# A depthwise convolution with a channel gate: boxes in runs of 896 bytes, tap sums in four groups, one more convolution ahead of the gate's sum, and input asked for by ScalarE

## The edit

Four edits. (1) The scratch tensor holds the two blocks of rows interleaved element by element, so that a box comes in one load of 896-byte runs in place of two of 448 bytes: 30 loads of 112 KB in place of 60 of 56 KB. The setup that writes the scratch is adapted (13 small copies in place of 7), and matmul and tap sums read boxes with a step of two elements. (2) The tap sums are taken in four groups of four quads, each once its boxes are there. (3) The convolution of the second quad of a gated half now stands ahead of the gate's matmul. (4) ScalarE, not SyncE, issues the input from quad 18 on, each load after it has evacuated the quad 18 before; the first four residuals are issued together once quad 13 has been convolved.

```diff
-    slides = nc.dram_tensor("slides_scratch", (2, C, ROWS * SLIDE), f32).ap()
+    slides = nc.dram_tensor("slides_scratch", (C, ROWS, 2 * SLIDE), f32).ap()
-        boxes = nc.alloc_sbuf_tensor_at("boxes", [P, PAIRS, 2 * KEPT], f32, offset=room)
+        boxes = nc.alloc_sbuf_tensor_at("boxes", [P, PAIRS, KEPT, 2], f32, offset=room)
...
+        def load_x(eng, i):
+            if i >= NQ:
+                return
+            before = i - XS
+            need(eng, conv_done, 2 * before + 2)
+            if before >= 0 and before // QUADS % 2 == 1:
+                eng.wait_ge(x_summed, 3 * (before // QUADS // 2 * QUADS + before % QUADS) + 2)
+            n, half = i // QUADS // HALVES, i // QUADS % HALVES
+            eng.dma_start(patch(i), blocks[n, half, quad_of(i)]).then_inc(x_loaded[slot(i)], 16)
...
                 for j in range(2):
-                    for rb in range(2):
-                        src = bass.AP(slides.tensor, (rb * C + HC * j + 2 * q) * ROWS * SLIDE,
-                                      [[SLIDE, 2 * ROWS], [ROWS, PW], [1, KEPT]])
-                        sp.dma_start(boxes[:, 2 * q + j, KEPT * rb:KEPT * rb + KEPT], src).then_inc(box_loaded[q], 16)
+                    src = bass.AP(slides.tensor, (HC * j + 2 * q) * ROWS * 2 * SLIDE,
+                                  [[2 * SLIDE, 2 * ROWS], [2 * ROWS, PW], [1, 2 * KEPT]])
+                    sp.dma_start(boxes[:, 2 * q + j].rearrange("p e b -> p (e b)"), src).then_inc(box_loaded[q], 16)
...
             for q in range(2, QUADS):
                 load_box(q)
-                load_x(q + 2)
+                load_x(sp, q + 2)
             for i in range(XS, NQ + QUADS):
-                load_x(i)
-                if i in (XS + 3, XS + 6, XS + 9, XS + 12):
-                    load_res((i - XS) // 3 - 1)
+                if i == 2 * QUADS - 1:
+                    sp.wait_ge(conv_done, 2 * (i - XS) + 2)
+                    for v in range(MAIN - 1):
+                        load_res(v)
...
# ScalarE, at the end of the turn of quad i
                     evacuate(i)
                     if i % 2 == 1:
                         store_out(act, u)
+                load_x(act, i + XS)
...
# VectorE, tables()
-                for q in range(1, QUADS):
-                    dve.wait_ge(box_loaded[q], 64)
                 dve.wait_ge(first_summed, 2 * FIRST)
-                for t in range(2):
-                    reach = BLK if t == 0 else KEPT - BLK
-                    taps = bass.AP(boxes, BLK * t, [[PAIRS * 2 * KEPT, P], [KEPT, 2 * PAIRS], [1, reach]])
-                    nc.vector.reduce_sum(tapsum[:, :, t], taps, axis=AXIS).then_inc(tables_made, 1)
+                for g in range(0, PAIRS, 8):
+                    for q in range(max(g // 2, 1), g // 2 + 4):
+                        dve.wait_ge(box_loaded[q], 32)
+                    for t in range(2):
+                        for rb in range(2):
+                            taps = boxes[:, g:g + 8, BLK * t:min(BLK * t + BLK, KEPT), rb]
+                            nc.vector.reduce_sum(tapsum[:, g:g + 8, rb, t], taps, axis=AXIS
+                                                 ).then_inc(tables_made, 1)
...
# TensorE
                 conv(i, 0, 1)
                 if k % 2 == 1:
+                    conv(i + 1, 0, 1)
                     sum_parts(k // 2 + 1)
-                    conv(i + 1, 0, 1)
                     pe.wait_ge(w2_done, k // 2 + 1)
```

More of the change, by code:

```diff
@@ L89, in conv_se_kernel @@
         ob1 = sb("ob1", [P, 1])
-        tapsum = sb("tapsum", [P, PAIRS * 2, 2])
+        tapsum = sb("tapsum", [P, PAIRS, 2, 2])
         wtap = sb("wtap", [P, R, 4 * PAIRS])
@@ L243, in _ @@
             sp.dma_start(first_raw[0], first[0]).then_inc(first_loaded[0], 16)
[L245 to L253, removed]
             def load_box(q):
@@ L279, in store_slides @@
                     c = slice(HC * h + first, HC * h + end)
-                    sp.dma_start(slides[:, c].rearrange("b c e -> c b e"), stage[c].rearrange("c (b e) -> c b e", b=2)
-                                 ).then_inc(stage_stored[first // 4], 16)
+                    sp.dma_start(slides[c].rearrange("c r e -> c (r e)"), stage[c]).then_inc(stage_stored[first // 4], 16)
             sp.dma_start(first_raw[1], first[1]).then_inc(first_loaded[1], 16)
-            load_x(1)
-            sp.wait_ge(stage_made, KS)
+            load_x(sp, 1)
+            sp.wait_ge(stage_made, 2 * KS - 1)
             store_slides(0, 4)
-            load_x(2)
+            load_x(sp, 2)
             store_slides(4, HC)
             load_box(1)
-            load_x(3)
+            load_x(sp, 3)
             for q in range(2, QUADS):
                 load_box(q)
-                load_x(q + 2)
+                load_x(sp, q + 2)
             for i in range(XS, NQ + QUADS):
-                load_x(i)
-                if i in (XS + 3, XS + 6, XS + 9, XS + 12):
-                    load_res((i - XS) // 3 - 1)
+                if i == 2 * QUADS - 1:
+                    sp.wait_ge(conv_done, 2 * (i - XS) + 2)
+                    for v in range(MAIN - 1):
+                        load_res(v)
                 u = (i - XS - QUADS) // 2
@@ L324, in _ @@
             for k in range(KS):
-                taps = bass.AP(xres, k * SLIDE + (PW - 1) * ROWS, [[MAIN * Z, C], [SLIDE + 1, ROWS], [ROWS, KS]])
-                src = bass.AP(Y, TAPS + k * KS, [[YN, C], [0, ROWS], [1, KS]])
-                nc.gpsimd.tensor_copy(taps, src).then_inc(stage_made, 1)
+                for rb, count in ((0, ROWS - k), (1, k)):
+                    if count:
+                        o = ROWS - k if rb else 0
+                        at = (k + o) % ROWS * 2 * SLIDE + 2 * ((PW - 1) * ROWS + o) + rb
+                        taps = bass.AP(xres, at, [[MAIN * Z, C], [2 * SLIDE + 2, count], [2 * ROWS, KS]])
+                        src = bass.AP(Y, TAPS + k * KS, [[YN, C], [0, count], [1, KS]])
+                        nc.gpsimd.tensor_copy(taps, src).then_inc(stage_made, 1)
             for ap in (ident, dup_x, dup_o):
@@ L372, in _ @@
                 if i == 0:
-                    act.wait_ge(stage_made, KS)
+                    act.wait_ge(stage_made, 2 * KS - 1)
                     act.wait_ge(small_copied, 5)
@@ L393, in first_box @@
                 dve.wait_ge(first_summed, 2 * p + 1)
-                nc.vector.tensor_tensor(boxes[:, p], raw[0], raw[2], ALU.add).then_inc(first_summed, 1)
+                nc.vector.tensor_tensor(boxes[:, p].rearrange("p e b -> p (e b)"), raw[0], raw[2], ALU.add).then_inc(first_summed, 1)
             def z_in(u, hh):
@@ L410, in tables @@
             def tables():
-                for q in range(1, QUADS):
-                    dve.wait_ge(box_loaded[q], 64)
                 dve.wait_ge(first_summed, 2 * FIRST)
-                for t in range(2):
-                    reach = BLK if t == 0 else KEPT - BLK
-                    taps = bass.AP(boxes, BLK * t, [[PAIRS * 2 * KEPT, P], [KEPT, 2 * PAIRS], [1, reach]])
-                    nc.vector.reduce_sum(tapsum[:, :, t], taps, axis=AXIS).then_inc(tables_made, 1)
-                dve.wait_ge(tables_made, 2)
+                for g in range(0, PAIRS, 8):
[6 more added lines that the diff above has]
+                                                 ).then_inc(tables_made, 1)
+                TAPSUMS = 4 * PAIRS // 8
+                dve.wait_ge(tables_made, TAPSUMS)
                 dve.wait_ge(fc1_loaded, 16)
@@ L432, in tables @@
                                         ).then_inc(tables_made, 1)
-                dve.wait_ge(tables_made, 7)
+                dve.wait_ge(tables_made, TAPSUMS + 5)
                 nc.vector.reduce_sum(part[:, :], prod, axis=AXIS).then_inc(tables_made, 1)
-                dve.wait_ge(tables_made, 8)
+                dve.wait_ge(tables_made, TAPSUMS + 6)
                 nc.vector.scalar_tensor_tensor(out=hid_bias[:, :], in0=part[:, :], scalar=1.0 / HALVES, in1=fc1b,
@@ L467, in gate_head @@
                 if n == 1:
-                    dve.wait_ge(tables_made, 11)
+                    dve.wait_ge(tables_made, 4 * PAIRS // 8 + 9)
                 nc.vector.tensor_tensor(prodx[:, :, :], bass.AP(wins, 0, [[8 * QUADS, P], [0, R], [1, 8 * QUADS]]), wtap[:, :, :],
@@ L570, in conv @@
                     elif i < QUADS:
-                        pe.wait_ge(box_loaded[q], 64)
+                        pe.wait_ge(box_loaded[q], 32)
                 for rb in blocks_:
@@ L579, in conv @@
                             for j in range(2):
-                                taps = boxes[at:at + rows, 2 * q + j, KEPT * rb + BLK * t:KEPT * rb + BLK * t + reach]
+                                taps = boxes[at:at + rows, 2 * q + j, BLK * t:BLK * t + reach, rb]
                                 window = bass.AP(xT, xT[at:at + 1].offset + slot(i) * XQ + j * XH + t * KB1 + rb,
@@ L678, in _first @@
     cols = col[:, None] + np.arange(reach)
-    out = np.zeros((2, 2, ROWS, PW, 3, 2, reach, ROWS), np.float32)
```

(3 more changed lines are left out.)

## The program it belongs to

```python
# x: (16, 64, 256, 256) float32
xm = _dwconv(x, w7, b7, 3) + _dwconv(x, w5, b5, 2) + _dwconv(x, w3, b3, 1)   # depthwise 7x7, 5x5, 3x3
y = jnp.mean(xm, axis=(2, 3))
y = jax.nn.relu(y @ fc1_w.T + fc1_b)
y = jax.nn.sigmoid(y @ fc2_w.T + fc2_b)            # one gate for each image and channel
x_se = xm * y[:, :, None, None]
out = jnp.einsum('nchw,oc->nohw', x_se, w1x1[:, :, 0, 0]) + b1x1[None, :, None, None]
return out + x
```

## Baseline

| | before |
|---|---|
| time, median of 3 runs | 411.88 us (410.58 to 412.99) |
| the profiled execution | 410.39 us, span of its slowest core 408.6 us |
| spans of the 8 cores | 404.2 to 408.6 us, granted clock 0.88 to 0.90 |
| TensorE matmul busy | 331.6 us (81%) |
| VectorE busy | 226.7 us (55%) |
| ScalarE busy | 94.6 us (23%) |
| DMA | 109.32 MB, 27778 packets, 10788 of them under 512 B |
| queue of SyncE, of ScalarE | 74.57 MB, 34.30 MB |
| `boxes` loads | 60 of 56 KB, 4.3 us to landing |
| `xT` (input) loads of SyncE | 63 of 561 KB, 14.0 us to landing |
| waits in the chain that ended last | DMA 15%, of it `xT<-in_blocks` 12% |

### Its profile

How to read it: one execution, slowest core, us unless ns; L and a number is a source line. 1 busy time by engine, 2 the same in 40 slices (tenths; PEclk the granted TensorE clock), 3 DMA queues, 4 the chain that set the end, 5 groups by cost and what they waited for, 6 DMA issues and landing times.

```text
span 408.6 us, 7184 instructions; the slowest of 8 cores (404.2 to 408.6 us)
## 1 busy us (share of the span) xinstructions
PE 331.6 (81%) x3092; PEld 95.7 (23%) x3092; DVE 226.7 (55%) x270; ACT 94.6 (23%) x197; POOL 5.9 (1%) x23
## 2 busy tenths in 40 slices
PE   6899999500069999999999999940999999968792
PEld 2333333100022222222222222210222222211120
DVE  1100001999584555533758888655485444268993
ACT  1124444200020322332222222320223222220000
POOL 5000000000000000000000000000000000000000
PEclk9689999855569999999999999985799999977955
DMA  8788989999905799999999999998258999933554
GB/s 211 211 215 213 248 221 228 314 337 322 328 28 178 269 312 323 315 315 306 326 327 324 329 313 346 332 314 290 81 245 313 317 326 361 303 134 130 245 243 205
DMA packets 27778, 109.32 MB, mean 268 GB/s; under 512 B 10788, under 2 KB 10980, under 8 KB 19556
## 3 DMA queue, kind: packets, MB, share of 16 engines
q1 hardware_dynamic: 22772, 74.57, 61.4%
q10 hardware_dynamic: 4976, 34.30, 20.6%
HBM read 74.62 MB, written 34.24 MB: 266 GB/s over the span
## 4 chain that ended last, share of the span: by engine, by line
PE 70%; DMA 15%; DVE 6%; SPq 4%; issue 2%; ACT 1%; DVEq 1%; POOL 0%; ACTq 0%; POOLq 0%
PE ps_conv L583 52%; PE ps_mix L605 17%; DMA xT<-in_blocks 12%; DVE Y L398 2%; SPq L275 2%; SPq L253 2%; DVE late L406 1%; DMA slides_scratch<-xres 1%; PE ps_conv L605 1%; DMA Y<-in_params 1%; DMA boxes<-slides_scratch 1%; DVE xres L406 1%; ACT Y L357 1%; SPq L262 1%; DVE inner L449 1%
## 5 line engine op out<-in xcount | busy, mean ns | idle before, releaser
L583 PE MATMUL ps_conv<-xT,boxes 64*64 64x512 f32 (+3 forms) x2048 | 240.7, 612 | 4.2 <-DVE boxes L394 2.4
L583 PEld LDWEIGHTS ps_conv<-xT,boxes 64*64 64x64 f32 (+3 forms) x2048 | 72.9, 129 | 165.8 <-issue 147.7
L406 DVE SCALAR_TENSOR_TENSOR xres<-ps_mix,ob,xres 128x1024 f32<-128x1024 f32 x48 | 59.4, 1279 | 87.4 <-PE ps_mix L605 87.4
L605 PE MATMUL ps_mix<-Y,w 32*64 32x512 f32 x832 | 69.1, 650 | 6.6 <-DVE Y L398 6.1
L398 DVE STREAM_TRANSPOSE Y<-Y 128x1024 f32<-128x1024 f32 x60 | 70.6, 1218 | 3.7 <-ACT Y L357 3.7
L354 ACT ACTIVATE Y<-ps_conv,cbias 128x512 f32<-128x512 f32 x64 | 45.8, 730 | 99.8 <-PE ps_mix L605 41.0
L357 ACT ACTIVATE Y<-ps_conv,cbias 128x512 f32<-128x512 f32 x64 | 43.1, 732 | 106.6 <-PE ps_mix L605 79.0
L449 DVE TENSOR_REDUCE inner<-xT 128x34 f32<-128x1054 f32 x32 | 39.8, 1244 | 12.7 <-DMA xT<-in_blocks 12.6
L615 PE MATMUL ps_mix<-part,ones 128*128 128x4 f32 x4 | 1.2, 365 | 55.2 <-DVE part L483 55.2
L418 DVE TENSOR_REDUCE tapsum<-boxes 128x64 f32<-128x4096 f32 (+1 forms) x2 | 7.7, 3880 | 52.4 <-DMA boxes<-slides_scratch 52.4
L605 PEld LDWEIGHTS ps_mix<-Y,w 32*64 32x64 f32 x832 | 14.0, 135 | 58.5 <-issue 27.8
(11 more groups left out here) (56 smaller groups left out, 38.7 us busy)
## 6 DMA issues: line engine op xcount, KB each, us to landing
xT<-in_blocks SPq DMA_DIRECT2D x63, 561.0 KB, 14.0
xres<-in_residual SPq DMA_DIRECT2D x25, 1024.0 KB, 17.7
out_tiles<-xres ACTq DMA_DIRECT2D x25, 1024.0 KB, 11.0
late<-in_residual SPq DMA_DIRECT2D x7, 1024.0 KB, 9.8
out_tiles<-late ACTq DMA_DIRECT2D x7, 1024.0 KB, 4.0
boxes<-slides_scratch SPq DMA_DIRECT2D x60, 56.0 KB, 4.3
xres<-in_first SPq DMA_DIRECT2D x2, 336.0 KB, 5.5
slides_scratch<-xres SPq DMA_DIRECT2D x2, 294.0 KB
```

Source lines behind the costliest of these rows:

```text
L406: nc.vector.scalar_tensor_tensor(out=part_, in0=banks[:, 2 * b:2 * b + 2].rearrange("p t e -> p (t e)"), scalar=ob1[:, 0:1], in1=part_, op ...
L583: last = mm(ps_conv[BLK * j:BLK * j + reach, (2 * i + a) % 4], taps, window, start=(rb == 0 and t == 0), stop=(rb == 1 and t == 1))
L605: last = mm(banks[C * c:C * c + C, 2 * s + hf], w2[at:at + 32, :], z_rows(u, at, 2 * s + c), start=(turn == 0), stop=(turn == 1))
```

## A guess before measuring

DMA engines and VectorE were taken to bound the kernel up to the first gate, DMA traffic up to the second. The first gate stayed; 411.9 - 2.6 for the convolution, with perhaps 0.7 from queues filling gaps, gave 408.6 us, range 400 to 416.

## Measured

Change in run time: +2.0%.

The changed kernel took 420.61 us (median of 4 runs, 415.71 to 421.60) beside 411.23 us for the kernel before in the same rounds; the ratio is 1.020, interval 1.011 to 1.029. It is slower by 2.0%, and the interval reaches from 1.1 to 2.9%. The forecast was 408.6 us, with a range up to 416.

The account below looks back on a forecast made before the run.

Parts of the forecast that it names:

- twelve quads at 1.8 us each: Before the first gate: ScalarE's early requests for some twelve of quads 18 to 31 push the last box back to about 80 us.
- the gain set against it: Before the first gate: longer runs cut boxes from 1.8 to 1.1 us a quad, last box 10 us sooner on SyncE's queue alone.
- the 225 GB/s of the slowest core: Between 20 and 71 us: the DMA engines' rate in the kernel before, at which a quad takes 3.6 us.
- An aside of the forecast: Slower case: boxes gain little, queues split evenly, last box at 85 us, both gates move 5 us: 415 us; slower 0.23.
- The waits for input that were to vanish: VectorE's sums ahead of the first gate: about 4 us of waits for input at the end, expected to go away.
- the first gate was forecast where it was: First gate: at 113.8 us, what it was; what shorter tap sums save, the later box takes away.
- counted at 1.3 us for each gate: At both gates: gain of the earlier convolution, which ran 5 us on a cold engine, part returning as a cold start of mixing.
- a row of 24 us: Up to the second gate: TensorE waits 24 us for input, so DMA traffic sets that gate.
- The stretch between the gates: First to second gate: the thirty-fifth quad's later request costs about 1.8 us of traffic; input not queuing behind residuals gives about as much back.

## Review

### Why the prediction was wrong

The main cause of the measured outcome: ScalarE asks for quads 18 to 31 while boxes are still on their way, and those 8 MB push the last box from 64.6 us, where it lands when SyncE asks for them behind the boxes, to 84.8 us (means of the eight cores). VectorE can't start its sixteen sums of input before that box, and the first gate comes 34.8 us behind it at the earliest. With only these requests put back to SyncE, behind the boxes, the same kernel took 398.6 us in place of 420.6. With nothing but ScalarE's requests and the later residuals added to the kernel before, it took 434.5 in place of 411.8. With ScalarE asking for none, seven or all of them ahead of the last box, that box landed at 62.9, 74.8 and 84.8 us.

Step by step:

- The forecast saw that cause and sized it well: twelve quads at 1.8 us each, some 21 us on the last box. Measured were 20.2 us against the kernel in which SyncE asks for all input, and 21.9 against the one in which ScalarE asks only after the boxes. Some luck is in it: on the slowest core all fourteen quads had been asked for before the last box landed, not twelve. The way was not foreseen either: the box is late because SyncE's requests take longer, the last one ending at 70.8 us in place of 51.5.
- The step that failed is the gain set against it: boxes in runs of 896 bytes were put at 1.1 us a quad in place of 1.8, over fifteen quads 10 us off the last box. It was 3.7 us with SyncE asking for everything (64.6 against 68.3 us) and 5.4 (62.9 us) with nothing else asked for until the boxes had landed, so about 0.36 us a quad, and not 0.7. The forecast took the 225 GB/s of the slowest core as the rate before and by its terms expected 277 (0.803 MB in 2.9 us). On the mean of the cores it was 237 before and 269 with the longer runs, and the packets of the same 14.6 MB took the DMA engines 54.5 us in place of 56.2, so the boxes themselves became little cheaper. Most of the gain is gaps that closed, the DMA share going from 0.92 to 1.01. What had left the gaps was most likely SyncE, which before asked without a break, five requests for a quad at about 0.6 us each; that is read from its timeline and no run tried it alone.
- So the last box came at 84.8 us on the mean and 85.9 on the slowest core, not at 80. An aside of the forecast had priced a last box at 85 us at 415 us.
- From the last box on the forecast held: 1.9 us for the last tap sums, 3.1 for the tables and 28.8 for sixteen sums, together 33.8, against 34.8 measured to a point 0.7 us further on. The tap sums in groups save 5.5 us: with ScalarE's requests and the old tap sums it was 40.3 us from last box to gate. The waits for input that were to vanish did.
- Put together, the first gate was forecast where it was and came 8.2 us later: 16.5 us on the last box, less 5.5 for the tables and about 2.8 of waits for input that went away.
- The convolution ahead of the gate's sum was counted at 1.3 us for each gate, 2.6 in all. With it put back the first stretch behind each gate, to the end of the third group of mixing matmuls, took 15.9 us in place of 14.5 and 14.7. So the size was right, but the first gate's share did not reach the time: the stretch between the gates was 171.1 us with it put back and 171.6 in the changed kernel, and only the part behind the second gate was 1.8 us longer. In time the two kernels can't be told apart (421.7 and 420.6 us, with overlapping intervals).
- The forecast read a row of 24 us as TensorE waiting that long for input ahead of the second gate. The row is a transfer from request to landing, 257.2 to 281.4 us, and it ended a wait of VectorE's last sum; TensorE was idle there from about 270 to 286 us. That input sets the second gate holds all the same.
- The stretch between the gates was taken to stay as it was. On the mean it did (170.9 to 171.6 us), but in the profiled execution the slowest core of the changed kernel needed 174.8 us where that of before needed 169.6. The other kernels with ScalarE asking for the second image's input needed 168.1 to 168.9 us on the mean when their first gate was earlier, so the new order of requests there is hardly the cause. Core 0 ran at 299 to 308 GB/s between 40 and 120 us behind its gate, where it moved 312 to 318 before; why is open. Over four executions the slowest core was 8.2 us later than before and the mean of the cores 7.3, so this one core does not carry the result. The time beyond the price of 415 us has two parts that the traces show: that price moved both gates by 5 us, where the first moved by 8.2 on the mean, and, as its sum stands, it kept the whole gain of the convolution. The rest is not traced.

The waits agree with the Trainium skill, page "DMA: Bandwidth & Descriptors", section "Issuing engines are not separate DMA queues": DMAs asked for by different engines run on the same 16 DMA engines and interleave. Here the DMA share between 20 and 60 us was 1.02 when SyncE asked for everything and 0.99 when ScalarE joined in, so there was no room beside it, and a box took 11.9 us from request to landing in place of 7.4 (medians of the slowest cores).

### What to carry to other kernels

Ask first what the shared DMA engines are carrying when a critical transfer is in flight: a prefetch on a second queue is no background work, and it has to be asked for behind what somebody waits for, not as soon as its slot is free. Read the DMA share, the time from request to landing and the issuing engine's own timeline before calling a stretch limited by DMA. A share of 0.92 leaves less than a tenth to gain from closing gaps, and what longer runs save on the engines has to be measured: here it was 56.2 against 54.5 us. And holding a prefetch back must not leave the engines idle: with the requests 8 us too late, about half of the 22 us to be gained on the changed kernel was gone.

### What the runs showed that was not expected

Runs twice as long, with packets under 512 bytes down from 9015 to under 1000 ahead of the last box, saved the DMA engines only some 2 of 56 us for the same bytes. Traffic on one queue slows the requests on the other: the last box was asked for 19.3 us later because ScalarE had asked for input meanwhile. Many requests at once also hold the engine that asks: in the run with fifteen loads of 561 KB released together, ScalarE spent 19.80 us on twelve of them, and its next evacuation waited 20.02 us. And where four residuals (4.2 MB) stand in a queue may be worth as much as a change of the kernel's tiling: with them behind quads 18 to 31, and ScalarE asking from quad 32 on, the first gate came at 99.9 us in place of 106.3 and the kernel took 398.6 us in place of 407.1.
